# Joining the two partial sums of a half on VectorE, and ten or nine tiles summed by DMA

**Trace summary.** The page is one execution under the profiler, slowest core; times in us unless marked ns, Lnnn a source line. Parts: engine busy times, 40 slices in busy tenths (PEclk is TensorE's granted clock), DMA queues, the critical chain, the costliest instruction groups (busy, mean ns, idle before and its releaser), DMA issues. The chain is left out here.

```text
span 1817.4 us, 44439 instructions
## 1 busy us (share of the span) xinstructions
PE 1649.2 (91%) x17050; PEld 795.6 (44%) x17051; DVE 1372.3 (76%) x1729; ACT 1238.5 (68%) x1573; POOL 496.9 (27%) x638
## 2 busy tenths in 40 slices
PE   6986899999999999999999999972499999999984
PEld 3543233333333433333333333321266666777662
DVE  3776688889899899899799899998545554555546
ACT  3665799999899899898899999973422222222222
POOL 2010122222522423323324324323022222222220
PEclk8998899999999999999999999986699999999995
DMA  4664789878888988897798889888311111111117
GB/s 135 185 192 121 198 176 186 179 166 166 193 177 169 192 181 175 182 187 163 170 188 185 189 167 194 187 235 289 111 41 41 40 40 41 41 41 38 41 39 277
DMA packets 116234, 268.96 MB, mean 148 GB/s; under 512 B 18158, under 2 KB 54974, under 8 KB 115826
## 3 DMA queue, kind: packets, MB, share of 16 engines
q0 software_dynamic: 53520, 192.03, 49.1%
q1 hardware_dynamic: 62034, 74.28, 13.2%
q10 hardware_dynamic: 528, 0.52, 0.1%
HBM read 71.05 MB, written 31.23 MB: 56 GB/s over the span
## 5 line engine op out<-in xcount | busy, mean ns | idle before, releaser
L903 ACT ACTIVATE r<-ps 128x1024 f32<-128x1024 f32 x732 | 690.8, 1112 | 34.1 <-PE ps L749 23.7
L1198 DVE TENSOR_TENSOR r<-r 128x2048 f32<-128x2048 f32 x246 | 563.4, 2290 | 53.7 <-ACT r L903 36.1
L749 PE MATMUL ps<-big 98*32 98x512 f16 x8192 | 571.2, 383 | 32.6 <-PEq L171 18.5
L749 PEld LDWEIGHTS ps<-big 98*32 98x32 f16 x8192 | 191.1, 96 | 520.7 <-issue 246.3
L767 PE MATMUL ps<-r,big 128*32 128x512 f32 x2928 | 380.3, 595 | 0.0
L1369 ACT ACTIVATE r<-ps 128x512 f16<-128x512 f32 (+1 forms) x142 | 61.9, 488 | 340.0 <-PE ps L1321 340.0
L903 ACT ACTIVATE late<-ps 128x1024 f32<-128x1024 f32 x292 | 283.9, 1113 | 10.9 <-DMA r<-late 3.4
L1314 PE MATMUL ps<-big,r 128*128 x1704 | 272.1, 309 | 10.3 <-issue 8.3
L1198 DVE TENSOR_TENSOR r<-r,late 128x2048 f32<-128x2048 f32 x99 | 226.8, 2291 | 26.6 <-ACT late L903 19.3
L704 POOL DMA_DIRECT2D r<-r x170 | 144.2, 848 | 328.6 <-DMA r<-r 132.1
L1397 DVE TENSOR_TENSOR r<-ps,r 128x512 f16<-128x512 f32 (+1 forms) x142 | 72.5, 552 | 192.1 <-ACT r L1369 192.1
(11 more groups left out here) (226 smaller groups left out, 1373.2 us busy)
## 6 DMA issues: line engine op xcount, KB each, us to landing
r<-r POOLq DMA_DIRECT2D x224, 512.0 KB, 5.8
r<-late POOLq DMA_DIRECT2D x76, 512.0 KB, 5.7
wst<-in_w POOLq DMA_DIRECT2D x16, 682.0 KB, 6.2
big<-in_w SPq DMA_DIRECT2D x16, 682.0 KB, 13.5
klx<-xrows SPq DMA_DIRECT2D x72, 132.0 KB, 2.1
big<-expert_out SPq DMA_DIRECT2D x8, 1024.0 KB, 13.3
big<-klx SPq DMA_DIRECT2D x96, 64.0 KB, 2.0
big<-q_dram SPq DMA_DIRECT2D x168, 32.0 KB, 2.8
```

The lines of the kernel that those rows point to most:

```text
L749: m = pe.matmul(ps[r * D:(r + 1) * D, score_banks(h) + b], K8[0:KR, f * HALF + j, t * P + r * D:t * P + (r + 1) * D], Q8[0:KR, f, j, :], s ...
L903: s.activation(Pb[i % NP][:, 2 * a:2 * a + 2], ps[:, at:at + 2], ACT.Exp).then_inc(expd, 1)
L1198: v.tensor_tensor(sums[:, hf % 2], sums[:, hf % 2], Pb[i % NP], ALU.add).then_inc(v_sum, 1)
```

**Starting point.**

| what | value |
|---|---|
| median of 3 runs | 1818.62 us (1815.56 to 1819.67) |
| the profiled execution, its own time | 1819.19 us |
| its span | 1817.4 us, granted clock 0.954 |
| busy in the span: PE, DVE, ACT, POOL | 91%, 76%, 68%, 27% |
| from 200 to 1175 us (975 us): PE, DVE, ACT, POOL busy | 956.90, 881.91, 913.58, 321.47 us |

**Computes.**

```python
xf = _ln_c(x).reshape(b, c, hw)                    # c = 256, hw = 4096
qkv = jnp.einsum('oc,bcs->bos', w_qkv, xf)         # 8 heads of 32 channels
q, k = _l2norm(q), _l2norm(k)
attn = softmax(jnp.einsum('bhsd,bhtd->bhst', q, k) * temperature, axis=-1)
out = jnp.einsum('bhst,bhtd->bhsd', attn, v)
x = x + jnp.einsum('oc,bchw->bohw', w_proj, out)
# then a mixture of experts (8 experts, top 2) on the 4096 tokens
```

**Patch.** VectorE adds `dsums` to `sums` in one instruction at tile 2 of the following half, where GpSimd's two accumulating DMAs did it before. `whole` counts in ones instead of sixteens. The lists of the tiles that DMAs add become one longer: ten tiles in odd halves, nine in even ones (the last half keeps its eight).

```diff
+    AT_JOIN = 2
...
-        return (3, 6, 9, 13, 16, 19, 22, 25, 28) if hf % 2 else (3, 7, 10, 14, 17, 20, 24, 27)
+        return (3, 6, 8, 11, 14, 17, 20, 22, 25, 28) if hf % 2 else (4, 7, 10, 13, 16, 19, 22, 25, 28)
...
                             elif hf:
-                                g.wait_ge(whole, 16 * PIECES * hf)
+                                g.wait_ge(whole, hf)
...
-                    if hf < LAST:
-                        g.wait_ge(v_sum, VH[hf + 1])
-                        for a in range(PIECES):
-                            part = slice(a * PH, (a + 1) * PH)
-                            g.wait_ge(dma_sum[a], 16 * ND[hf + 1])
-                            g.dma_start(flat(sums[:, hf % 2, part]), flat(dsums[:, part]), accum_op=ALU.add).then_inc(whole, 16)
-                    if hf >= 4 and hf % 2 == 0:
-                        scatter(hf // 2 - 2, 2 * TW - 1)
...
-                        pe.wait_ge(whole, 16 * PIECES * (hf + 1))
+                        pe.wait_ge(whole, hf + 1)
...
+                def join(hf):
+                    v.wait_ge(v_sum, VH[hf + 1])
+                    for a in range(PIECES):
+                        v.wait_ge(dma_sum[a], 16 * ND[hf + 1])
+                    v.tensor_tensor(sums[:, hf % 2], sums[:, hf % 2], dsums, ALU.add).then_inc(whole, 1)
...
                     if hf and t == AT_TAKE:
                         take(hf - 1)
+                    if hf and t == AT_JOIN:
+                        join(hf - 1)
```

**Estimate beforehand.** ScalarE's two exponentials per tile were taken to set the pace, TensorE close behind. From 1818.6 us, 8 us of stalls go and 1 us returns, giving 1811.6; predicted 1811.5 us, range 1803 to 1822.

**After the run.** New time over old: 1.0076, so slower.

| | before | after |
|---|---|---|
| median, seven runs each | 1819.53 us | 1836.35 us |
| ratio, 95% interval | | 1.0076 (1.0048 to 1.0105) |
| profiled execution, its own time and span | 1819.19 and 1817.4 us | 1836.76 and 1835.0 us |
| its granted clock | 0.954 | 0.953 |
| busy: PE, DVE, ACT, POOL | 91%, 76%, 68%, 27% | 90%, 75%, 68%, 28% |

The account below looks back on a forecast made before the run.

Parts of the forecast that it names:

- The pace of a half: Attention tiles, about 190 to 1,215 us: sixteen halves were taken to last about 64 us each.
- What tightens is the chain ... it lands near 63 us ... it shouldn't wait.: Within a half: ten DMA tiles at about 5.8 us make 58 of 64 us, done before the join at about 69.
- About 1 us may come back as new waits in odd halves.: Odd halves: two gaps of only two tiles (4 us) are shorter than a transfer, giving back about 1 us.
- eight boundaries: Boundaries between halves where, if the chain of ten runs late, the join was said to wait 3 us each.
- The first copy 2 to 3 us sooner: Boundary between halves: the first copy into the DMA sum starts near 708 instead of 710.37, some 2 to 3 us sooner.
- ScalarE's stalls fall by 8 of 12 us: Attention tiles: ScalarE's 12.0 us of waiting for DMAs still reading tile buffers should fall by some 8 us.
- VectorE's total hardly moves.: VectorE's work over the attention tiles: 15 joins come and 15 tile adds go, each 2.29 us.
- The rival that the prediction named: Half boundaries: a late chain stalls the join in VectorE's in-order queue, holding ScalarE up; about 1830 us, slower given 0.16.

**Why the prediction was wrong: a chain of transfers judged by an average half.**

The main cause: in odd halves the changed list has tile 22 summed by DMA two tiles after tile 20, in a serial chain of transfers that already runs behind, so tile 22's buffer comes free about 2 us late and ScalarE, which writes it again for tile 29, stalls, in every odd half. The seven odd halves 1 to 13 grew from 420.3 to 438.0 us, more than the whole loss of 16.8 us. Moving the last three DMA tiles of that list from 22, 25, 28 to 23, 27, 30, with nothing else touched, gave 1821.28 us, where the kernel before took 1818.98 beside it, and brought those halves to 423.6.

Point by point:

- **The pace of a half.** The prediction took 64 us for every half, 2 us per tile. The traces show two kinds: odd halves took 59.8 us before, with 1.81 us per tile, and even halves 4 to 14 took 68.3 us, since the projections stand there. Ten tiles of 5.8 us were set against the longer average; they run in the short kind. There three tiles take 5.4 us, less than a transfer's 5.8.
- **"What tightens is the chain ... it lands near 63 us ... it shouldn't wait."** This is the step that failed: that ten transfers fit in an odd half was checked against the join alone. The chain's first copy starts 9.6 us into the half, its nine further steps take 49.5 us, and the second piece of tile 28 is issued at 62.1 and lands near 68. The last transfer against the join was checked, and rightly (the join never waited in front of its add); every earlier transfer against the tile seven places on was not. There the wait was: 1.9 us ahead of tile 29 and 0.7 us at the half's end, on average. The buffers bear a piece that is issued up to 5.2 us after its tile is ready. The first gap of two tiles, from 6 to 8, took the chain from 1.8 to 4.4 us behind, and the second, from 20 to 22, from 4.9 to 7.1.
- **"About 1 us may come back as new waits in odd halves."** The odd halves grew by 17.7 us. The two short gaps were seen but priced far too low: they repeat in seven halves, and a delay in the chain is handed on to all later transfers, as no gap behind them is long enough to take it up. The prediction wrote of eight boundaries; seven odd halves lead into an even one.
- **The first copy 2 to 3 us sooner.** Right in kind. It moved from 11.7 to 9.6 us into odd halves and from 15.1 to 10.4 us into even ones, and it still starts right behind the join, 0.3 us after its end. In even halves the join alone doesn't do it: with the join moved and the lists kept the copy came at 15.6 us, with the lists changed and the join left to DMAs at 12.1. An earlier place for the join was not tried.
- **ScalarE's stalls fall by 8 of 12 us.** The wait ahead of tile 10 of even halves 4 to 14, 2.5 us each on average before, did go. Only 5.6 us of these 15 arrived in all even halves, and 4.6 of them in a single half, so that gain is not clear of the spread between runs: tile 3 now waits 0.6 us for the last transfer of the odd half before it, and the wait at tile 21 for the first projection is 1.0 us longer. The residual's load took 6.6 us in place of 5.2, and TensorE waited 8.7 us in seven places for it in place of 4.0 us in three:

```profile
PE ps L798 <- DMA late<-in_x: 8.7, 7, 2.1
```

- **"VectorE's total hardly moves."** Right for the change: 1372.3 us before, 1370.1 after. The rival that the prediction named, a join that holds up VectorE's queue, is not what cost the time here, as the join never waited for the chain, VectorE waited more for ScalarE (81 us against 55) and TensorE never for VectorE's copy of the denominators. That its 1830 us lies nearer to the measured time than the forecast does is luck. But a VectorE that falls behind does hold ScalarE up one step away: with the join moved but the old lists kept the kernel took 1841.79 us, with the join and only the odd list put back 1840.18 us. In both the odd halves are nearly free of stalls (418 us), and VectorE leaves them some 8.5 us behind, at which the even halves grow by 19.5 and 15.7 us against before. With only the odd list put back ScalarE waited 0.6 and 1.3 us ahead of tiles 9 and 10 of each even half from 4 on for VectorE's adds, and TensorE 10.4 us in six places for VectorE's copy of the denominators. With the lists moved and the join left to DMAs it took 1849.85 us, its odd halves 460.2 us.
- **Half 0** was not looked at: its 3.6 us come for the larger part from the even list's tile 19 standing behind GpSimd's constants: ScalarE waits 3.5 us for it, where 1.3 us were lost at this point before. All four kernels with the new even list and full transfers show it (67.4 to 68.0 us), and the one with the old list doesn't (63.8).

So neither half of the change is good alone, each one costs over 20 us, and together they cost 16.8, of which a different choice of three places gives back nearly all (2.3 us are left against the kernel before, and its interval, 0.9981 to 1.0034, includes no difference). That halving the accumulating transfers' size, with half of those sums left out, gave 1803.10 us with odd halves of 418.2 agrees; but it eases the DMA engines for all users, so how much of that run is the chain's alone stays open. Moving tile 22 alone was not tried, nor the moved places together with the old list in half 0.

**What to carry to other kernels.**

Check a serial chain of transfers link by link: for each, when it can be issued, when it lands and who wants the buffer, with the pace of the very stretch in which it runs. A mean over stretches of 60 and 68 us hid a chain that runs out of slack in the short ones. And two short gaps in one chain add up, unless a long gap stands between them. When work moves from one engine to another, both the giver's and the taker's backlog at the next boundary count; the engine's busy share over the stage doesn't show it.

**What the runs showed of the hardware.**

An accumulating transfer of 512 KB within the core's memory took 5.7 to 5.9 us from issue to landing here, one of 256 KB 3.3 to 3.4 us. The plain copy of 512 KB that starts a half took 3.1 us for its first piece, in the kernel with the 256 KB transfers; the second piece, issued mostly 0.5 us behind the first, took 4.0 us in the changed kernel (both are medians). The Trainium skill, "DMA: Bandwidth & Descriptors", section "Anatomy of one DMA", gives a fixed 2.0 us plus the bytes over 436 GB/s for a DMA from GpSimd's queue; for 512 KB that makes an estimate of 3.2 us. The first piece of the plain copy agrees with it, the accumulating transfer took nearly twice as long, and for it the measurement decides. Here two pieces of a tile were in flight beside each other most of the time, so the runs don't tell how much of the 5.8 us is the adding and how much the other piece.
